# Attention layer of a four-layer GNN kernel: the numerators of tile 31 ahead of the next chunk's tile 0, and the four copies of v split around the last square

## The chip, the core and the metric

The kernel runs on one core of a Trainium2 chip. The metric is the device time of one execution in microseconds (us), lower is better. TensorE is called PE here, VectorE DVE, ScalarE ACT, GpSimd POOL and SyncE SP, as in the profile.

## What is computed

Four graph layers run one after the other on the same 4096 nodes with 128 features, each followed by a residual sum and a layer norm. The change lies in the third, the attention layer, which has 4 heads of 32 features (`adj` is 4096 x 4096; almost all of its entries are zero):

```python
def _L2_gnn_ref(x, adj_matrix, weight, att_src, att_dst, bias):
    h_prime = (x @ weight.T).reshape(n, heads, f_out)
    alpha_src = jnp.sum(h_prime * att_src, axis=-1)
    alpha_dst = jnp.sum(h_prime * att_dst, axis=-1)
    C = alpha_src[None, :, :] + alpha_dst[:, None, :]
    adj_t = adj_matrix.T[..., None]
    tau = adj_t * jnp.exp(jnp.maximum(0.2 * C, C))
    tau_sum = jnp.sum(tau, axis=1, keepdims=True)
    att_weights = tau / tau_sum
    z = jnp.einsum('mnh,nhf->mhf', adj_t * att_weights, h_prime)
    return z.reshape(n, heads * f_out) + bias

x = _layernorm(x + _L2_gnn_ref(x, adj, ...), axis=-1)
```

For every target node and head there is a denominator (the sum of `tau`) and 32 numerators (the sum of `adj * tau * h`).

## The kernel before

The attention layer works through 8 chunks `c` of 512 target nodes; a chunk goes through 32 tiles `nt` of 128 source nodes. A tile is one 128 x 512 piece of `adj` in `ring`, which SP loads in blocks of four tiles. Every engine has its own queue, written out by hand, and semaphores tie the queues together. What each does for a tile:

- **DVE** (`tau`, L1610): four instructions, one per head in the order 3, 2, 1, 0. Each reads the chunk's values v of its head, which lie in PSUM bank 0 to 3, and the tile of `adj`, and writes one of four slots of `tau`.
- **POOL** (`square`, L479): multiplies `tau` of three heads (or of two, at odd tiles and at tiles 2, 10, 18, 26) by `adj` into `tau2`.
- **ACT**: `l2_square_a` (L1142) squares the tile of `adj` into `a_sq`; `l2_square_masked` (L1149, at odd tiles and at tiles 2, 10, 18, 26 also L1152) squares `tau` of head 3 (and 2) into `tau2`. The square of `adj` for tile nt+1 stands behind the masked squares of tile nt.
- **PE**: three steps, each of one matmul on each quarter of the array's columns. A quarter is called a strip here: strip 0 writes PSUM partitions 0 to 31, strip 3 partitions 96 to 127. The denominators `l2_den` (L705 on strips 0 and 1, L706 on strip 2, L707 on strip 3) read `tau`; the low sums `l2_low_sums` (L720, L723 or L728, L724 or L730, and L737 on strip 3) read `tau2` and `a_sq`; the numerators `l2_num` (L757 on all four) read POOL's and ACT's `tau2`. The tiles 2, 10, 18 and 26 have two more matmuls (L734 and L735) in the low sums. The numerators run one tile behind, so the order is den(nt), low(nt), num(nt-1).

The last matmul of num(nt) raises `l2_mult`. It sets `tau2`, `a_sq` and `ring` slots free: POOL's product and ACT's square of tile nt+4 wait for it, and so do SP's loads. DVE's tile nt+4 waits for den(nt), which raises `l2_den_read`.

At the border of two chunks some more happens. ACT copies the next chunk's v of each head from `vnext` into its PSUM bank (`l2_live`, L1096), each as soon as DVE is done with that head's last tile. In ACT's queue the four copies stand behind the square of `adj` for tile 31, which waits for num(27), and ahead of the masked squares of tile 31. Behind the next chunk's first masked square, `l2_take` (L1106, L1107) copies the denominators (bank 5) and the low sums (bank 7) to SBUF; PE's den(0) waits for the first copy and low(0) for the second. `l2_take_numerators` (L1111) copies bank 4 behind the square of `adj` for tile 1, once num(31) of the old chunk is done. The old chunk's further tail (a transposition of its sums by L675 and L676 behind tile 2's matmuls, its norm, its projection) is mixed into the next chunk's tiles.

PE's queue at the border is: ..., low(31), num(30), den(0), low(0), num(31), den(1), low(1), num(0), ...

Of the kernel before, what the change touches and what calls it, by code (L numbers as in the profile page):

```python
# [15 lines left out]
NT = N // P  # L16
# [7 lines left out]
HEADS = 4  # L24
# [13 lines left out]
HEAD_ORDER = (3, 2, 1, 0)  # L38
MASKED = 3
LATE = NT - TPC  # L40
HALF = 2
# [12 lines left out]
def half_masked(nt):  # L54

    return nt % 2 == 1 or nt % NT in EXTRA
# [45 lines left out]
def gnn_layers_kernel(nc, adjT, adj, x_nat, x_T, wpack, cpack, rpack, out):  # L102
# [5 lines left out]
    with ctx:  # L108
# [381 lines left out]
        def _(pe):  # L490
# [170 lines left out]
            def l2_transpose_v():  # L661
                pe.wait_ge(l1_exps, 3 * NCH)
                for h in range(HEADS):
                    last = mm(bank[6][h * NT:(h + 1) * NT, 0:P], vm[:, :, h], ident[:, :], start=True, stop=True)
                last.then_inc(l2_v_tr, 1)

            def l2_tail_low(c):
                if c > 0:
                    pe.wait_ge(l2_h, c)
                else:  # L670
                    pe.wait_ge(l2_v_rows, 1)
                pe.wait_ge(l2_acc_taken, c + 1)
                for t in range(TPC):
                    at, q = t * (2 * FO + 2 * HEADS), slice(t * P, (t + 1) * P)
                    mm(bank[6][:, at:at + 2 * FO], low[:, q], sel_n, start=True, stop=True)  # L675
                    last = mm(bank[6][:, at + 2 * FO:at + 2 * FO + 2 * HEADS], agg2[:, q], sel_d,  # L676
                              start=True, stop=True)
                last.then_inc(l2_den_tr, 1)

            def l2_tail_numerators(c):  # L680
                pe.wait_ge(l2_rden, 2 * c + 2)
                transpose(bank[6], agg, l2_tail_tr)

            def l2_transpose(c):
                pe.wait_ge(l2_norm, c + 1)
                transpose(bank[6], stage, l2_tr)

            def l2_project(c):
                pe.wait_ge(l2_xt, c + 1)
                for t in range(TPC):  # L690
                    last = mm(bank[6][:, t * P:(t + 1) * P], stageT[:, t * P:(t + 1) * P], wp[:, W3N:W3N + F],
                              start=True, stop=True)
                last.then_inc(l2_h_ps, 1)

            def l2_den(c, nt, tail):

                flags = dict(start=(nt == 0), stop=(nt == NT - 1))
                slot = nt % NTAU
                if tail and nt == 0:
                    pe.wait_ge(l2_den_taken, c)  # L700
                if not tail and nt == LATE:
                    pe.wait_ge(l2_late, 1)
                pe.wait_ge(l2_tau, (c * NT + (nt + 1)) * HEADS)
                for h in range(HALF):
                    mm(bank[5][h * FO:h * FO + 1, :], en[:, nt, h:h + 1], tau[:, slot, h, :], **flags)  # L705
                mm(bank[5][HALF * FO:HALF * FO + 2, :], wd_h[:, nt, :], tau[:, slot, HALF, :], **flags)  # L706
                mm(bank[5][MASKED * FO:MASKED * FO + 3, :], wd_m[:, nt, :], tau[:, slot, MASKED, :],  # L707
                   start=(nt == 0), stop=False).then_inc(l2_den_read, 1)
# [32 lines left out]
            def l2_num(c, nt, tail):  # L741

                flags = dict(start=(nt == 0), stop=(nt == NT - 1))
                slot = nt % NTAU
                if tail and nt == 0:
                    pe.wait_ge(l2_acc_taken, c)
                pe.wait_ge(l2_sq_g, c * NT + (nt + 1))
                for h in range(HEADS):
                    if h == MASKED:
                        g = wg[:, nt * FO:(nt + 1) * FO]  # L750
                    elif h == HALF and nt in EXTRA:
                        g = wgx[:, 0, EXTRA.index(nt), :]
                    elif h == HALF and half_masked(nt):
                        g = wg_h[:, nt // 2 * FO:(nt // 2 + 1) * FO]
                    else:
                        g = gat[:, nt * P + h * FO:nt * P + (h + 1) * FO]
                    last = mm(bank[4][h * FO:(h + 1) * FO, :], g, tau2[:, slot, h, :], **flags)  # L757
                last.then_inc(l2_mult, 1)

            def l2_chunk(c, tail):  # L760
                for nt in range(NT):
                    l2_den(c, nt, tail)
                    l2_low_sums(c, nt, tail)
                    if nt > 0:
                        l2_num(c, nt - 1, tail)
                    elif tail:
                        l2_num(c - 1, NT - 1, tail)
                    if tail and nt == 2:
                        l2_tail_low(c - 1)
                    if tail and nt == 6:  # L770
                        l2_tail_numerators(c - 1)
                    if tail and nt == 16:
                        l2_transpose(c - 1)
                    if tail and nt == 18:
                        l2_project(c - 1)
                    if not tail and nt == TPB:
                        l2_transpose_v()
# [73 lines left out]
        def _(act):  # L851
# [232 lines left out]
            rstd_seed(NCH - 1, l1_var, l1_seed)  # L1084


            def l2_live(c, first=False):

                for i, h in enumerate(HEAD_ORDER):
                    if not first:  # L1090
                        act.wait_ge(l2_tau, (c * NT - 1) * HEADS + (i + 1))
                    if i == 0 and first:
                        act.wait_ge(l2_vnext, HEADS)
                    elif i == 0:
                        act.wait_ge(l2_v_in, 16 * c)
                    fn(bank[h], vnext[:, h, :], ACT.Copy).then_inc(l2_v, 1)  # L1096
# [7 lines left out]
            def l2_take(c):  # L1104
                act.wait_ge(l2_low, c + 1)
                fn(agg2[:, :], bank[5], ACT.Copy).then_inc(l2_den_taken, 1)  # L1106
                fn(low[:, :], bank[7], ACT.Copy).then_inc(l2_low_taken, 1)  # L1107

            def l2_take_numerators(c):
                act.wait_ge(l2_mult, (c + 1) * NT)  # L1110
                fn(agg[:, :], bank[4], ACT.Copy).then_inc(l2_acc_taken, 1)  # L1111
# [16 lines left out]
            def l2_keep_x(c):  # L1128
                act.wait_ge(l2_norm, c + 1)
                fn(xb[:, chunk(c)], stage[:, :], ACT.Copy).then_inc(l2_x_kept, 1)  # L1130
# [6 lines left out]
            def l2_square_a(c, nt, first):  # L1137
                if nt % TPB == 0:
                    block_loaded(act, 2, c, nt // TPB)
                if not (first and nt < NTAU):  # L1140
                    act.wait_ge(l2_mult, c * NT + (nt - NTAU + 1))
                fn(a_sq[nt % NTAU][:, :], ring[:, nt // TPB % RING, nt % TPB, :], ACT.Square).then_inc(l2_a_sq, 1)  # L1142

            def l2_square_masked(c, nt, first):
                slot = nt % NTAU
                if first and nt < NTAU:
                    act.wait_ge(kp_out[nt], 16 * NCH)
                act.wait_ge(l2_tau, (c * NT + nt) * HEADS + 1)
                fn(tau2[:, slot, MASKED, :], tau[:, slot, MASKED, :], ACT.Square).then_inc(l2_c_sq, 1)  # L1149
                if half_masked(nt):  # L1150
                    act.wait_ge(l2_tau, (c * NT + nt) * HEADS + 2)
                    fn(tau2[:, slot, HALF, :], tau[:, slot, HALF, :], ACT.Square).then_inc(l2_c_sq, 1)  # L1152

            def l2_chunk(c, tail, prepare, first=False):
                l2_square_a(c, 0, first)
                for nt in range(NT):
                    if prepare and nt == NT - 1:
                        l2_live(c + 1)
                    l2_square_masked(c, nt, first)
                    if tail and nt == 0:  # L1160
                        l2_take(c - 1)
                    if nt < NT - 1:
                        l2_square_a(c, nt + 1, first)
                    if tail and nt == 0:
                        l2_take_numerators(c - 1)
                    if tail and nt == 13:
                        l2_rstd_seed(c - 1)
                    if tail and nt == 15:
                        l2_normalise(c - 1)
                    if tail and nt == 16:  # L1170
                        l2_keep_x(c - 1)
                    if tail and nt == 17:
                        l2_keep_xt(c - 1)
                    if first and nt == TPB:
                        l2_keep_v()
                    if first and nt == 2 * TPB:
                        l2_late_constants()
# [649 lines left out]
```

## Time and profile before

| | us |
|---|---|
| median of 3 runs | 1573.13 |
| lowest and highest | 1572.71, 1574.31 |
| profiled execution, its own time | 1573.99 |
| its span, first to last instruction | 1572.2 |
| PE busy in the span | 1509.0 (96%) |
| DVE busy | 1405.1 (89%) |
| ACT busy | 1036.4 (66%) |
| POOL busy | 851.7 (54%) |

The attention layer takes about 47% of the span, from 587 to 1323 us. There are seven borders between its chunks. PE counts as busy when any strip is at work, so its busy share hides strips that stand still. A matmul of 512 columns in fp32 shows as two records that start 0.43 us apart on the same strip; records of the four strips at about the same time are merged only where they have the same form. The end of a matmul's record is modelled and reaches over the start of the next, so starts are what is read. In each chunk from 680 to 1323 us the granted clock of PE is 1.00 of its full 2.4 GHz.

### The profile page before, as it was taken

The numbers are of one execution on the slowest core, as the hardware profiler recorded it, in microseconds if no ns is written. First come the engines' busy times: TensorE is split into PE (matmuls) and PEld (weight loads), VectorE is DVE, ScalarE is ACT, GpSimd is POOL, SyncE is SP. The second block draws the span as 40 slices with busy tenths as digits, with TensorE's granted clock in tenths as the row PEclk, the third lists the DMA queues.
The fourth block names the chain that finished last, engine by engine and source line by source line (L and its number), as shares of the span: only waits on it lengthen the run. The fifth ranks groups of instructions, "written<-read, shape, count | busy, mean of one in ns | idle before, by whom it ended". The sixth has DMA issues, their size and how long they took to land.

```text
span 1572.2 us, 23821 instructions
## 1 busy us (share of the span) xinstructions
PE 1509.0 (96%) x8646; PEld 609.0 (39%) x8646; DVE 1405.1 (89%) x2033; ACT 1036.4 (66%) x1298; POOL 851.7 (54%) x303
## 2 busy tenths in 40 slices
PE   8999999899999979999999999999999999899998
PEld 3444454344444432333333333333333333444446
DVE  4677678899999989999999999999999999799895
ACT  2343435999999985555655555565555556988984
POOL 2444433011111119999999999999999995000000
PEclk9999999999999988999999999999999999999999
DMA  9878888988888842432232333223232225688881
GB/s 367 327 286 310 330 298 316 327 319 334 317 335 320 321 187 83 135 108 95 95 121 95 108 108 106 94 97 119 97 108 108 81 92 217 258 304 304 323 296 53
DMA packets 49003, 326.13 MB, mean 207 GB/s; under 512 B 5265, under 2 KB 5650, under 8 KB 10770
## 3 DMA queue, kind: packets, MB, share of 16 engines
q1 hardware_dynamic: 42720, 281.23, 49.5%
q10 hardware_dynamic: 6194, 43.61, 7.0%
q8 instruction: 68, 1.11, 0.3%
q14 instruction: 21, 0.17, 0.0%
HBM read 280.71 MB, written 44.11 MB: 207 GB/s over the span
## 4 chain that ended last, share of the span: by engine, by line
PE 68%; ACT 13%; DVE 12%; issue 5%; DMA 1%; POOL 0%; ACTq 0%; DVEq 0%; SPq 0%
PE ps L757 15%; PE ps L516 15%; PE ps L720 12%; PE ps L705 12%; PE ps L800 3%; ACT work L958 3%; DVE work L1697 2%; DVE ring L1696 2%; PE ps L825 2%; ACT work L962 2%; ACT work L952 2%; PE ps L707 1%; PE ps L737 1%; PE ps L495 1%; DVE work L1487 1%
## 5 line engine op out<-in xcount | busy, mean ns | idle before, releaser
L479 POOL TENSOR_TENSOR work<-work,ring 128x1024 f32<-128x1024 f32 (+1 forms) x256 | 708.5, 2812 | 47.5 <-DVE work L1610 33.9
L1610 DVE SCALAR_TENSOR_TENSOR work<-ps,wn,ring 128x512 f32<-128x512 f32 x1024 | 678.7, 743 | 14.3 <-ACT ps L1096 10.3
L757 PE MATMUL ps<-work,gat 128*32 128x512 f32 x1216 | 295.4, 592 | 0.0
L720 PE MATMUL ps<-work,gat 128*32 128x512 f32 x512 | 263.4, 596 | 9.9 <-ACT work L1152 7.3
L705 PE MATMUL ps<-work,en 128*1 128x512 f32 x1024 | 266.0, 595 | 1.6 <-DVE work L1610 1.6
L737 PE MATMUL ps<-ring,wd_a 128*3 128x512 f32 x512 | 263.2, 596 | 0.0
L707 PE MATMUL ps<-work,wd_m 128*3 128x512 f32 x512 | 263.1, 596 | 0.0
L706 PE MATMUL ps<-work,wd_h 128*2 128x512 f32 x512 | 263.1, 596 | 0.0
L757 PE MATMUL ps<-work,wp 128*32 128x512 f32 x512 | 261.3, 592 | 0.0
L516 PE MATMUL ps<-ring,xa 128*128 128x512 f32 x512 | 228.4, 602 | 5.2 <-DMA ring<-in_adjT_dram 5.0
L516 PE MATMUL ps<-ring,xb 128*128 128x512 f32 x512 | 231.2, 603 | 0.0
L800 PE MATMUL ps<-work,xt 128*128 128x512 f32 x448 | 198.5, 601 | 7.4 <-ACT work L1209 4.4
L1142 ACT ACTIVATE t<-ring 128x512 f32<-128x512 f32 x128 | 80.7, 630 | 157.9 <-PE ps L757 157.9
L462 POOL TENSOR_TENSOR xa<-stage,bc 128x512 f32 (+1 forms) x8 | 38.9, 4860 | 265.6 <-DVE stage L1341 265.6
L1149 ACT ACTIVATE work<-work 128x512 f32<-128x512 f32 x256 | 157.7, 616 | 2.0 <-DVE work L1610 2.0
L516 PEld LDWEIGHTS ps<-ring,xa 128*128 128x128 f32 x512 | 96.7, 193 | 120.5 <-issue 115.4
L516 PEld LDWEIGHTS ps<-ring,xb 128*128 128x128 f32 x512 | 97.6, 194 | 115.2 <-issue 115.2
L724 PE MATMUL ps<-work,attd 128*32 128x512 f32 x256 | 131.8, 596 | 0.0
L757 PE MATMUL ps<-work,t 128*32 128x512 f32 x256 | 130.7, 592 | 0.0
L800 PEld LDWEIGHTS ps<-work,xt 128*128 128x128 f32 x448 | 84.8, 192 | 113.9 <-issue 101.2
L757 PEld LDWEIGHTS ps<-work,gat 128*32 128x32 f32 x1216 | 68.6, 110 | 141.0 <-issue 126.3
L720 PEld LDWEIGHTS ps<-work,gat 128*32 128x32 f32 x512 | 54.6, 110 | 158.4 <-issue 120.8
(267 smaller groups left out, 2933.7 us busy)
## 6 DMA issues: line engine op xcount, KB each, us to landing
ring<-in_adjT_dram SPq DMA_DIRECT2D x152, 1024.0 KB, 7.0
ring<-in_adj_dram SPq DMA_DIRECT2D x64, 1024.0 KB, 4.8
s_kept<-work ACTq DMA_DIRECT2D x40, 1024.0 KB, 7.9
work<-s_kept SPq DMA_DIRECT2D x40, 1024.0 KB, 5.0
vnext<-v_rows SPq DMA_DIRECT2D x7, 1024.0 KB, 9.9
out_dram<-stage SPq DMA_DIRECT2D x7, 256.0 KB, 5.5
xt<-in_x_T_dram ACTq DMA_DIRECT2D x1, 1536.0 KB, 7.2
xa<-in_x_nat_dram SPq DMA_DIRECT2D x1, 1024.0 KB, 12.4
```

Source lines behind the costliest of these rows:

```text
L479: nc.gpsimd.tensor_tensor(tau2[:, nt % NTAU, 0:k, :], tau[:, nt % NTAU, 0:k, :], a.unsqueeze(1).broadcast_to([P, k, CH]), ALU.mult).then_i ...
L516: last = mm(to, x[:, jt * P:(jt + 1) * P], ring[:, b % RING, t, :], start=(jt == 0), stop=(jt == NT - 1))
L705: mm(bank[5][h * FO:h * FO + 1, :], en[:, nt, h:h + 1], tau[:, slot, h, :], **flags)
L706: mm(bank[5][HALF * FO:HALF * FO + 2, :], wd_h[:, nt, :], tau[:, slot, HALF, :], **flags)
L707: mm(bank[5][MASKED * FO:MASKED * FO + 3, :], wd_m[:, nt, :], tau[:, slot, MASKED, :], start=(nt == 0), stop=False).then_inc(l2_den_read, 1)
L720: mm(bank[7][0:FO, :], g_m, tau2[:, slot, MASKED, :], **flags)
L724: mm(bank[7][2 * FO:3 * FO, :], neg_h[:, nt // 2 * FO:(nt // 2 + 1) * FO], tau2[:, slot, HALF, :], start=False, stop=(nt == NT - 1))
L737: last = mm(bank[5][MASKED * FO:MASKED * FO + 3, :], wd_a[:, nt, :], a, start=False, stop=(nt == NT - 1))
L757: last = mm(bank[4][h * FO:(h + 1) * FO, :], g, tau2[:, slot, h, :], **flags)
L800: last = mm(sum_bank(c), xt[:, jt * P:(jt + 1) * P], inv[:, b, t * CH:(t + 1) * CH], start=(b == order[0] and t == 0), stop=(b == order[-1 ...
L1149: fn(tau2[:, slot, MASKED, :], tau[:, slot, MASKED, :], ACT.Square).then_inc(l2_c_sq, 1)
L1610: v.scalar_tensor_tensor(out=tau[:, nt % NTAU, h, :], in0=bank[h], scalar=wn[:, nt, h:h + 1], in1=a, op1=ALU.mult, op0=ALU.is_lt if h == M ...
```

## The change

Two orders change, both at the border of two chunks; no instruction is added or removed.

On PE, the numerators of the old chunk's tile 31 are issued ahead of the new chunk's den(0) and low(0), and no longer behind them. On ACT, two of the four copies of v (of the heads 3 and 2) are issued ahead of the square of `adj` for tile 31; the other two (heads 1 and 0) stay between that square and the masked squares of tile 31.

```diff
             def l2_chunk(c, tail):
                 for nt in range(NT):
+                    if tail and nt == 0:
+                        l2_num(c - 1, NT - 1, tail)
                     l2_den(c, nt, tail)
                     l2_low_sums(c, nt, tail)
                     if nt > 0:
                         l2_num(c, nt - 1, tail)
-                    elif tail:
-                        l2_num(c - 1, NT - 1, tail)
...
-            def l2_live(c, first=False):
-
-                for i, h in enumerate(HEAD_ORDER):
+            def l2_live(c, first=False, begin=0, end=HEADS):
+
+                for i, h in list(enumerate(HEAD_ORDER))[begin:end]:
                     if not first:
                         act.wait_ge(l2_tau, (c * NT - 1) * HEADS + (i + 1))
...
                 for nt in range(NT):
                     if prepare and nt == NT - 1:
-                        l2_live(c + 1)
+                        l2_live(c + 1, begin=HALF)
                     l2_square_masked(c, nt, first)
                     if tail and nt == 0:
                         l2_take(c - 1)
+                    if prepare and nt == NT - 2:
+                        l2_live(c + 1, end=HALF)
                     if nt < NT - 1:
                         l2_square_a(c, nt + 1, first)
```

PE's queue at the first border, before. The first row is the last matmul of num(30); then follow den(0), low(0) and num(31):

```order
L757 MATMUL ps<-work,wp 32x512
L705 MATMUL ps<-work,en 1x512 x2
L706 MATMUL ps<-work,wd_h 2x512
L707 MATMUL ps<-work,wd_m 3x512
L720 MATMUL ps<-work,gat 32x512
L728 MATMUL ps<-rows,gat 32x512
L730 MATMUL ps<-t,gat 32x512
L737 MATMUL ps<-ring,wd_a 3x512
L757 MATMUL ps<-work,gat 32x512 x2
L757 MATMUL ps<-work,t 32x512
L757 MATMUL ps<-work,wp 32x512
```

The same place after the change:

```order
L757 MATMUL ps<-work,wp 32x512
L757 MATMUL ps<-work,gat 32x512 x2
L757 MATMUL ps<-work,t 32x512
L757 MATMUL ps<-work,wp 32x512
L705 MATMUL ps<-work,en 1x512 x2
L706 MATMUL ps<-work,wd_h 2x512
L707 MATMUL ps<-work,wd_m 3x512
L720 MATMUL ps<-work,gat 32x512
L728 MATMUL ps<-rows,gat 32x512
L730 MATMUL ps<-t,gat 32x512
L737 MATMUL ps<-ring,wd_a 3x512
```

The four matmuls of num(31) moved over the eight of den(0) and low(0).

ACT's queue at the same border, as one piece of the difference. L1149 ahead of it is the masked square of tile 30, L1142 on `a_sq` the square of `adj` for tile 31, L1096 the copies of v, L1149 and L1152 behind them the masked squares of tile 31:

```order
 L1149 ACTIVATE work<-work 128x512
-L1142 ACTIVATE a_sq<-ring 128x512
-L1096 ACTIVATE ps<-vnext 128x512 x4
-L1149 ACTIVATE work<-work 128x512
-L1152 ACTIVATE work<-work 128x512
-L1187 UNCONDITIONAL_BRANCH
-L1187 ISA
+L1096 ACTIVATE ps<-vnext 128x512 x2
+L1142 ACTIVATE a_sq<-ring 128x512
+L1096 ACTIVATE ps<-vnext 128x512 x2
+L1149 ACTIVATE work<-work 128x512
+L1152 ACTIVATE work<-work 128x512
```

Two of the four copies moved over the square of `adj`; the rest of the rows keeps its order.

## Rows read from the trace of the kernel before

**Rows 1.** Busy time by engine in one chunk: us, each engine, clock, DMA share, GB/s.

```profile
864.00:956.00 92.00, 91.11 (x820) 29.02 (x816) 89.84 (x150) 53.47 (x101) 88.84 (x33) 1.00 0.31 104
```

**Rows 2.** Waits of the whole run: us in total, times, longest.

```profile
DVE work L1610 <- ACT ps L1096: 10.3, 7, 2.7
...
PE ps L720 <- ACT work L1152: 7.3, 8, 1.1
...
PEld ps L705 <- ACT agg L1106: 5.2, 7, 0.7
```

**Rows 3.** Timeline of PE at two borders: start, us, line, operands [idle <-releaser].

```profile
864.51 0.60 PE L705 MATMUL ps<-work,en 128*1 128x512 f32 x2
...
954.54 0.60 PE L757 MATMUL ps<-work,gat 128*32 128x512 f32 x2
...
954.59 0.59 PE L737 MATMUL ps<-ring,wd_a 128*3 128x512 f32 x1
...
955.45 0.59 PE L757 MATMUL ps<-work,wp 128*32 128x512 f32 x1
...
956.29 0.60 PE L705 MATMUL ps<-work,en 128*1 128x512 f32 x2
...
957.31 0.59 PE L737 MATMUL ps<-ring,wd_a 128*3 128x512 f32 x1
...
958.17 0.59 PE L757 MATMUL ps<-work,wp 128*32 128x512 f32 x1
...
960.96 0.62 PE L720 MATMUL ps<-work,gat 128*32 128x512 f32 x1 [0.89 <-ACT work L1152]
...
960.98 1.02 PE L737 MATMUL ps<-ring,wd_a 128*3 128x512 f32 x2
```

**Rows 4.** Timeline of ACT at the second of these borders.

```profile
946.74 0.62 ACT L1149 ACTIVATE work<-work 128x512 f32<-128x512 f32 x1
948.78 0.63 ACT L1142 ACTIVATE a_sq<-ring 128x512 f32<-128x512 f32 x1 [1.42 <-PE ps L757]
949.32 2.14 ACT L1096 ACTIVATE ps<-vnext 128x512 f32<-128x512 f32 x4
...
955.64 0.60 ACT L1106 ACTIVATE agg<-ps 128x512 f32<-128x512 f32 x1 [2.07 <-PE ps L737]
...
956.62 0.63 ACT L1142 ACTIVATE t<-ring 128x512 f32<-128x512 f32 x1
959.27 0.60 ACT L1111 ACTIVATE agg<-ps 128x512 f32<-128x512 f32 x1 [2.03 <-PE ps L757]
...
960.29 0.62 ACT L1152 ACTIVATE work<-work 128x512 f32<-128x512 f32 x1
```

**Rows 5.** Timeline of DVE in the chunk between them.

```profile
888.56 2.73 DVE L1610 SCALAR_TENSOR_TENSOR work<-ps,wn,ring 128x512 f32<-128x512 f32 x4 [0.37 <-PE ps L707]
...
949.93 12.60 DVE L1610 SCALAR_TENSOR_TENSOR work<-ps,wn,ring 128x512 f32<-128x512 f32 x19 [1.26 <-ACT ps L1096]
```

**Rows 6.** Timeline of POOL: tile 0 at the first border, a chunk's waits, single tiles.

```profile
678.40 3.49 POOL L479 TENSOR_TENSOR work<-work,ring 128x1536 f32<-128x1536 f32 x1
...
879.30 16.37 POOL L479 TENSOR_TENSOR work<-work,ring 128x1536 f32<-128x1536 f32 x6 [1.87 <-PE ps L757]
896.81 66.60 POOL L479 TENSOR_TENSOR work<-work,ring 128x1536 f32<-128x1536 f32 x24 [1.14 <-DVE work L1610]
...
941.28 3.49 POOL L479 TENSOR_TENSOR work<-work,ring 128x1536 f32<-128x1536 f32 x1
...
947.09 3.48 POOL L479 TENSOR_TENSOR work<-work,ring 128x1536 f32<-128x1536 f32 x1
...
950.54 2.39 POOL L479 TENSOR_TENSOR work<-work,ring 128x1024 f32<-128x1024 f32 x1
```

**Rows 7.** Timeline of PE behind tile 2: last numerators on a strip, then full-width matmuls.

```profile
873.96 0.59 PE L757 MATMUL ps<-work,wp 128*32 128x512 f32 x1
874.49 0.43 PE L675 MATMUL ps<-wp,t 128*128 128x64 f32 x2
```

## The prediction

> **What bounds the kernel now.** I read the busy time of one chunk first, then the waits, then each engine's timeline across one border. In a chunk PE is busy 91.11 of 92 us, DVE 89.84, POOL 88.84, ACT 53.47 [rows 1]. Three engines are nearly full, so a gain on one lasts only as far as the next allows. Tile 0's den starts at 864.51 and again at 956.29 [rows 3]: a chunk takes 91.78 us. Who paces whom shows in the waits inside a chunk. POOL waits for PE once, 1.87 us at tile 6, and for DVE once, 1.14 us at tile 12 [rows 6]. DVE waits for PE's den reads once, 0.37 us at tile 11, and for ACT's copies of v once, 1.26 us at the border [rows 5]. PE waits for nobody inside a chunk; it stands still only at the border. So PE is the pacemaker. Without their waits the cycle of DVE would be 91.78 - 1.26 - 0.37 = 90.15 us, that of POOL 91.78 - 1.87 - 1.14 = 88.77 us. The busy share of PE hides what the border costs, since it counts a moment as busy when any strip works. I therefore follow strip 3, the last in each step. A matmul occupies a strip for 0.86 us (den(0) at 956.29 to low(0) at about 957.15; the two records are 0.43 us apart).
>
> **The border on strip 3 before.** low(31) starts at 954.59, num(30) at 955.45, so the strip is free at 956.31. den(0) starts with its group at 956.29, low(0) at 957.31 (0.14 late: it waits for the square that ACT starts at 956.62), num(31) at 958.17, den(1) 0.86 later at 959.03, low(1) at 960.98 instead of 959.89 [rows 3]. The last gap, 1.09 us, is a chain through ACT: num(31) ends, ACT copies bank 4 at 959.27, then squares tile 1's tau; the last square starts at 960.29 [rows 4], and 0.67 us later, at 960.96, low(1) begins [rows 3]. In the whole run PE waits 8 times on this line for L1152, 7.3 us in total [rows 2]. The loss on strip 3 is 0.14 + 1.09 = 1.23 us per border. Strip 0 loses more: it had run one matmul ahead (num(30) on it started at 954.54, with low(31) on strip 3, so it was free at 955.40) and stood until den(0) at 956.29, which waited for the copy that ACT started at 955.64 and that needs low(31) complete [rows 3, 4].
>
> **What the change does on PE.** It moves four matmuls and adds none, so only the waits count. num(31) needs POOL's tile 31, which starts at 950.54 and takes 2.39 us, done at 952.93 [rows 6]. Strip 0 can take num(31) at 955.40, strip 3 at 956.31. Then on strip 3: den(0) 957.17, low(0) 958.03, den(1) 958.89, low(1) 959.75. Each wait on the way is now met before strip 3 needs it. den(0) is released at 956.29 as before, 0.88 us early; low(0) at about 957.30, 0.73 us early. For low(1) the chain through ACT starts sooner: before, num(31) on strip 3 started at 958.17 and ACT's copy at 959.27, 1.10 us behind; now 956.31 + 1.10 = 957.41, which is after ACT's square of 956.62 + 0.63, so ACT is free. The last square follows 1.02 us behind the copy's start, as before (959.27 to 960.29), and PE 0.67 us behind that: 957.41 + 1.02 + 0.67 = 959.10, 0.65 us before strip 3 asks. So low(1) starts at 959.75 instead of 960.98 on strip 3: 1.23 us gained. On strip 0 low(1) moves from 960.96 to 959.10, 1.86 us. Which counts? Behind tile 2 the full-width matmuls of the tail start at 874.49, just when the last strip's numerators (873.96 plus 0.43) leave off [rows 7]. A strip that is ahead waits there; strip 3 sets the time. I take 1.23 us.
>
> The Trainium skill (TensorEngine Tiling (Array Packing), Key Properties) says that the strips are independent but that changing the tiling mode drains the engine. The rows agree, and it is why strip 0's larger gain is not carried past tile 2; without a drain the sum would go up to strip 0's figure.
>
> **What the change does on ACT and DVE.** A PE chunk of 91.78 - 1.23 = 90.55 us would outrun a DVE that keeps its pause at the border: 90.15 + 1.26 = 91.41 us. So the second half of the change is needed. Before, all four copies stood behind the square of adj that waits for num(27) until 948.78, and they started at 949.32, 0.52 us apart, though DVE had finished its tile 31 at 949.93 - 1.26 = 948.67 [rows 4, 5]. Now heads 3 and 2 are copied when ACT leaves tile 30's square (started at 946.74, the next 0.52 us on: about 947.3 and 947.8); DVE is done with head 3 at about 946.7 and head 2 at about 947.4 (a head takes 2.73 us / 4, with the last ending at 948.67), so neither copy waits long. The square still starts at 948.78, so what PE needs of it is not late. Heads 1 and 0 are copied from 949.30 and 949.82. DVE starts tile 0 at about 948.65, head 2 at 949.3, and wants head 1 at 949.97; before, it began 0.61 us behind a copy's start (949.32 to 949.93), so head 1 is ready at 949.91 and head 0 at 950.43, wanted at 950.6. That is just enough, and 0.40 us of room (90.55 - 90.15) stands behind it. The masked squares of tile 31 end about 1 us earlier than before. SP and POOL lose nothing: their waits on l2_mult for tile 31 come sooner, and low(31), the last reader of the old block, stays ahead of num(31).
>
> POOL, at 88.77 us, fits into 90.55. Its tile 6 waits for num(2), 1.23 us sooner, so of its 1.87 us 0.64 are left.
>
> **Sum.** Seven borders x 1.23 = 8.6 us. Nothing else changes, and what follows the attention layer starts from its last matmuls, so it shifts as a whole. The profiled execution took 1573.99 us around a span of 1572.2; it would take 1565.4. It stands 0.86 us above the median of 1573.13, so the median forecast is 1564.5 us, 0.55% less. 0.2% is about what a measurement of this kernel can tell from no change.
>
> **Rivals.**
> - *DVE keeps most of its pause*, since heads 1 and 0 still stand behind a square that PE releases at 948.78, with only 0.06 us of room. For it: that row. Against it: 0.40 us of room in the cycle. If the whole pause stayed, a chunk would take 91.41 us and the gain be 7 x 0.37 = 2.6 us: 1570.5 us. Half way, 1567.5. Chance 0.10, for the two together.
> - *Strip 0's gain counts*: 7 x 1.86 = 13.0, so 1560.1 us. Against it: [rows 7]. Chance 0.03.
> - *The wait only moves*: low(1) or a later step waits for another engine by as much as it gained, for instance because ACT's queue is held up by something that the copies now precede. 1573 us. Chance 0.05; every engine showed room above.
> - *Slower: POOL's tile 31 gates den(0).* PE's queue is in order, so with num(31) in front, den(0) and low(0) wait for POOL too. The point from which strip 3 suffers is POOL's end later than 956.31; the gain is gone at 957.54, 4.6 us later than 952.93. At the first border POOL is nearer: it begins tile 0 at 678.40, so tile 31 is done, while strip 3 wants num(31) at 956.31 - 3 x 91.78 = 680.97, 2.6 us later. DVE now works through what was its pause, beside POOL's tiles 30 and 31. If that slowed POOL by 5.6 us, each border would cost 1 us: 1580 us. Against it: POOL took 3.48 us at 947.09, beside the pause, and 3.49 at 941.28 without one [rows 6]. Chance 0.04.
>
> POOL's ends are the weakest readings here. The Trainium skill (Perfetto Trace Analysis, GPSIMD Instruction) calls a GPSIMD span unreliable and asks for the spacing of starts; the next tile starting without a wait at 678.40 bears the reading out, so it leaves the chance of the last rival small.
>
> **How the numbers follow.** The forecast has 0.78, the rivals 0.10, 0.03, 0.05 and 0.04. The forecast alone, with runs that spread by about 0.8 us and ends of 1.1 to 1.35 us a border, reaches from 1562.5 to 1566.5. To leave out no more than 2 in 10 with my sizes uncertain, I take in half of the first rival: 1562.0 to 1569.0. Faster by over 0.2% (below 1570.0) holds the forecast, strip 0 and about half of the first rival: 0.86. Within 0.2%: 0.10. Slower: 0.04.
>
> **What the profile after would show.** DVE's 1.26 us wait for L1096 gone at all seven borders. PE's wait for ACT L1152 at low(1) (0.89 us in its row) gone. Chunks of 90.5 us between two den(0). L1111 starting about 1.9 us sooner behind L1106. POOL's wait at tile 6 down to 0.6 us, DVE's at tile 11 still there. It is wrong if a wait for L479 stands ahead of num(31), if chunks take 91.4 with DVE waiting for L1096, or if the layers around the attention change length.

## The result and the profile after

| | before | after |
|---|---|---|
| median of the runs, us | 1572.92 (4 runs) | 1563.17 (4 runs) |
| lowest and highest, us | 1571.02, 1574.31 | 1562.55, 1564.15 |
| ratio, 95% interval | | 0.9928 [0.9911, 0.9945] |
| profiled execution, its own time, us | 1573.99 | 1564.15 |
| its span, us | 1572.2 | 1562.3 |

The kernel is faster. The medians differ by 9.75 us (0.62%), the ratio says 0.72%; on the 1572.92 us of before it gives 1561.6 us. A second comparison with five rounds, told below, gave 0.9938 [0.9926, 0.9950] and a median of 1563.59 us. I had forecast 1564.5 us: the direction and the rough size held, but all of these lie below it, and the first ratio lies below the range's lower end of 1562.0. The miss is narrow: on the same 1572.92 us the ratio's interval reaches from 1558.9 to 1564.3 us, and the second ratio gives 1563.2 us, inside the range.

The timeline of PE at the same two borders answers to [rows 3]; the columns are the same here and in all timelines below:

```profile
862.05 0.60 PE L705 MATMUL ps<-work,en 128*1 128x512 f32 x2
...
950.84 0.59 PE L737 MATMUL ps<-ring,wd_a 128*3 128x512 f32 x1
...
951.69 0.59 PE L757 MATMUL ps<-work,wp 128*32 128x512 f32 x1
...
952.54 0.60 PE L705 MATMUL ps<-work,en 128*1 128x512 f32 x2
952.55 0.59 PE L757 MATMUL ps<-work,wp 128*32 128x512 f32 x1
...
953.41 0.59 PE L707 MATMUL ps<-work,wd_m 128*3 128x512 f32 x1
...
954.27 0.59 PE L737 MATMUL ps<-ring,wd_a 128*3 128x512 f32 x1
...
955.13 0.59 PE L707 MATMUL ps<-work,wd_m 128*3 128x512 f32 x1
...
955.30 0.62 PE L720 MATMUL ps<-work,gat 128*32 128x512 f32 x1
...
955.99 0.59 PE L737 MATMUL ps<-ring,wd_a 128*3 128x512 f32 x1
```

On strip 3 the steps now follow each other without a gap, 0.86 us apart: low(31) at 950.84, num(30), num(31) at 952.55, den(0), low(0) at 954.27, den(1), low(1) at 955.99. From low(31) to low(1) it takes 5.15 us instead of 960.98 - 954.59 = 6.39. Strip 0 is still one matmul ahead and gets low(1) at 955.30. From den(0) to den(0) a chunk takes 952.54 - 862.05 = 90.49 us instead of 91.78.

ACT at this border, which answers to [rows 4]:

```profile
943.51 1.10 ACT L1096 ACTIVATE ps<-vnext 128x512 f32<-128x512 f32 x2
945.03 0.63 ACT L1142 ACTIVATE a_sq<-ring 128x512 f32<-128x512 f32 x1 [0.42 <-PE ps L757]
945.56 1.10 ACT L1096 ACTIVATE ps<-vnext 128x512 f32<-128x512 f32 x2
...
951.89 0.60 ACT L1106 ACTIVATE agg<-ps 128x512 f32<-128x512 f32 x1 [3.11 <-PE ps L737]
...
953.61 0.60 ACT L1111 ACTIVATE agg<-ps 128x512 f32<-128x512 f32 x1
954.10 0.62 ACT L1149 ACTIVATE work<-work 128x512 f32<-128x512 f32 x1
954.62 0.62 ACT L1152 ACTIVATE work<-work 128x512 f32<-128x512 f32 x1
```

The copy of bank 4 (L1111) starts 1.72 us behind that of bank 5 (L1106), before 3.63 us; the last square at 954.62 releases low(1) 0.68 us later. The square of adj still waits for PE.

DVE and POOL, which answer to [rows 5] and [rows 6]:

```profile
884.81 2.73 DVE L1612 SCALAR_TENSOR_TENSOR work<-ps,wn,ring 128x512 f32<-128x512 f32 x4 [0.37 <-PE ps L707]
...
923.76 31.73 DVE L1612 SCALAR_TENSOR_TENSOR work<-ps,wn,ring 128x512 f32<-128x512 f32 x48
```

```profile
875.55 16.35 POOL L479 TENSOR_TENSOR work<-work,ring 128x1536 f32<-128x1536 f32 x6 [0.60 <-PE ps L757]
893.06 64.20 POOL L479 TENSOR_TENSOR work<-work,ring 128x1536 f32<-128x1536 f32 x23 [1.17 <-DVE work L1612]
```

DVE goes over this border in one run of 48 instructions; the pause is gone. At the first border it is not: before, DVE waited 2.72 us there, and now it waits twice, 0.66 and 0.65 us. These two are all its waits for L1096 in the run. PE's wait for L1152 is gone at all seven borders; the one that is left stands inside the first chunk, at 609.8 us, as before. In us in total, times, longest:

```profile
DVE work L1612 <- ACT ps L1096: 1.3, 2, 0.7
PE ps L720 <- ACT work L1152: 1.1, 1, 1.1
```

DVE's wait at tile 11 is what it was, and POOL's wait at tile 6 fell from 1.87 to 0.60 us.

Where the 9.9 us of span went, from the windows view, with each execution cut near the first den and the last num of the attention layer. The columns are those of [rows 1]. First before, then after:

```profile
588.00:1324.00 736.00, 725.90 (x6504) 231.53 (x6504) 719.06 (x1170) 422.84 (x794) 709.68 (x257) 0.99 0.31 103
1324.00:1572.20 248.20, 232.97 (x644) 116.56 (x640) 203.13 (x264) 200.22 (x142) 0.00 (x0) 0.98 0.70 265
```

```profile
588.00:1315.00 727.00, 723.16 (x6504) 239.47 (x6504) 718.97 (x1170) 422.56 (x794) 711.33 (x257) 0.99 0.31 104
1315.00:1562.30 247.30, 233.78 (x644) 116.70 (x640) 202.99 (x264) 200.21 (x142) 0.00 (x0) 0.98 0.70 265
```

The first den starts at 588.21 and 588.19 us, so nothing was gained ahead of it. The last num starts 8.92 us earlier. The remaining 1.0 us was gained behind the attention layer, where the change touches nothing.

### The profile page after: what moved, and what is told of

The parts are those of the page before. It is cut to its first block, busy times and chain, and to the rows that moved or that the text cites. A ratio compares the mean times of both kernels' runs of the same rounds, so it can differ in the third digit from the quotient of the medians.

```text
span 1562.3 us, 23821 instructions
## 1 busy us (share of the span) xinstructions
PE 1505.0 (96%) x8646; PEld 616.2 (39%) x8646; DVE 1404.9 (90%) x2033; ACT 1036.5 (66%) x1298; POOL 853.3 (55%) x303
## 4 chain that ended last, share of the span: by engine, by line
PE 69%; DVE 13%; ACT 12%; issue 4%; DMA 1%; POOL 0%; DVEq 0%; ACTq 0%; SPq 0%
PE ps L516 16%; PE ps L757 15%; PE ps L705 12%; PE ps L720 11%; PE ps L800 3%; ACT work L958 3%; DVE work L1699 2%; DVE ring L1698 2%; PE ps L825 2%; ACT work L962 1%; ACT work L952 1%; PE ps L706 1%; DMA ring<-in_adjT_dram 1%; DVE work L1489 1%; PE ps L495 1%
## 5 line engine op out<-in xcount | busy, mean ns | idle before, releaser
L737 PE MATMUL ps<-ring,wd_a 128*3 128x512 f32 x512 | 263.2, 596 | 0.0
L707 PE MATMUL ps<-work,wd_m 128*3 128x512 f32 x512 | 263.2, 596 | 0.0
L1142 ACT ACTIVATE t<-ring 128x512 f32<-128x512 f32 x128 | 80.7, 630 | 162.3 <-PE ps L757 162.3
L1149 ACT ACTIVATE work<-work 128x512 f32<-128x512 f32 x256 | 157.8, 616 | 2.0 <-DVE work L1612 2.0
```

What stands on the lines that cost most here:

```text
L737: last = mm(bank[5][MASKED * FO:MASKED * FO + 3, :], wd_a[:, nt, :], a, start=False, stop=(nt == NT - 1))
```

## The experiments

Chunk lengths are read from den(0) to den(0) of two neighbouring chunks. Two executions of one kernel agree in them within 0.02 us, while their whole times differ by a us or more.

**The PE half alone.** The edit is the first hunk of the diff; the copies of v stay together.

> Only the PE half of the change: num(31) ahead of den(0) and low(0); the four copies of v stay together behind the square of adj for tile 31. Theory (PE's strip 3 loses 1.23 us a border to the order, and DVE's pause of 1.26 us at the border becomes the next bound): DVE's cycle with its pause is 90.15 + 1.26 = 91.41 us, so a chunk takes 91.4 us instead of 91.78 and the kernel gains 7 x 0.37 = 2.6 us, about 1570.3 us; DVE's wait for PE at tile 11 is gone, its wait for the copies stays. Rival (the ACT half is not needed, DVE's pause would shrink by itself because the square that it hangs on waits for PE, and PE is earlier): chunks of 90.5 us, about 1564 us. Rival (num(31) in front costs as much as it gives): 1573 us.

Measured: ratio 0.9939 [0.9923, 0.9954], median 1564.61 us.

```profile
952.89 0.60 PE L705 MATMUL ps<-work,en 128*1 128x512 f32 x2
...
1043.39 0.60 PE L705 MATMUL ps<-work,en 128*1 128x512 f32 x2
```

```profile
946.53 4.04 DVE L1610 SCALAR_TENSOR_TENSOR work<-ps,wn,ring 128x512 f32<-128x512 f32 x6 [0.63 <-ACT ps L1096]
```

A chunk takes 90.50 us, the same as with both halves. So my theory fell and its first rival holds. DVE's pause did not stay at 1.26 us; it shrank to 0.63, and the waits at tiles 6 and 11 went away. PE reached the end of the layer 726.74 us after its start, with both halves 726.78.

**The ACT half alone.** The edit is the other two hunks.

> Only the ACT half of the change: two copies of v ahead of the square of adj for tile 31, PE's order as before. Theory (PE is the pacemaker): the border on PE is unchanged, den(0) to den(0) stays at 91.78 us, the time at 1573 us; DVE's 1.26 us at the border turn up as a wait for PE's den reads elsewhere, at tile 11, which grows from 0.37 to about 1.6 us. Rival (DVE bounds the chunk): up to 7 x 1.26 = 8.8 us less, 1564 us.

Measured: ratio 0.9996 [0.9985, 1.0008], median 1572.68 us; a chunk takes 91.79 us. As expected, no gain.

```profile
954.92 0.60 PE L705 MATMUL ps<-work,en 128*1 128x512 f32 x2
...
1046.71 0.60 PE L705 MATMUL ps<-work,en 128*1 128x512 f32 x2
```

DVE crosses the border without a pause and then stands still for the same time, though one wait earlier than I had said, in front of the tail's first step behind tile 6, which needs PE's L676:

```profile
875.24 0.17 DVE L1547 TENSOR_TENSOR dsum<-vm,ps 128x16 f32<-128x16 f32 x1 [1.26 <-PE ps L676]
...
887.19 2.73 DVE L1612 SCALAR_TENSOR_TENSOR work<-ps,wn,ring 128x512 f32<-128x512 f32 x4 [0.37 <-PE ps L707]
```

**All four copies ahead of the square.**

```diff
-                    if prepare and nt == NT - 1:
-                        l2_live(c + 1, begin=HALF)
                     l2_square_masked(c, nt, first)
...
                     if prepare and nt == NT - 2:
-                        l2_live(c + 1, end=HALF)
+                        l2_live(c + 1, end=4)
```

> As the changed kernel, but all four copies of v stand ahead of the square of adj for tile 31. Theory (the room of 0.06 us for head 1 and 0.40 us in DVE's cycle is enough with two copies, and PE is the bound): no gain over the changed kernel, 1563 to 1564 us. The square of tile 31 then waits for DVE's last head, done 0.1 us before PE releases the square (948.67 against 948.78 before), and for two more copies, so it starts about 0.5 us later; low(30) on strip 0 wanted it 1.7 us after its end, so PE does not notice. Rival (DVE still loses time to copies 3 and 4 behind the square): some tenths of a us a chunk less, up to 2 us in all. Rival (the square of adj gates PE): slower, above 1565 us.

Measured: ratio 0.9933 [0.9914, 0.9952], median 1563.94 us; a chunk takes 1045.12 - 954.63 = 90.49 us. The square of adj started 6.96 us ahead of den(0), in the changed kernel 7.51, so it came 0.55 us later, and PE did not notice. All four copies in front, two or none: the chunk is the same on PE.

**The chain through ACT cut in the kernel before.**

```diff
                     l2_square_masked(c, nt, first)
+                    if tail and nt == 1:
+                        l2_take_numerators(c - 1)
...
-                    if tail and nt == 0:
-                        l2_take_numerators(c - 1)
```

> The kernel before with one other edit: ACT copies bank 4 (the numerators) behind the masked squares of tile 1 instead of ahead of them, so low(1) no longer hangs on num(31). PE's order and the copies of v are as before. Theory (of the 1.23 us that strip 3 loses at a border, 1.09 is the chain num(31), copy of bank 4, squares of tile 1, low(1)): low(1) on strip 3 starts straight behind den(1), a chunk takes 91.78 - 1.09 = 90.7 us, and the kernel gains 7 x 1.09 = 7.6 us, about 1565.5 us. Rival (what counts is that strip 0 runs one matmul ahead over the border, which this edit does not give): less than half of that gain, above 1569 us.

Measured: ratio 0.9949 [0.9931, 0.9967], median 1565.48 us; a chunk takes 90.69 us.

```profile
951.44 0.60 PE L705 MATMUL ps<-work,en 128*1 128x512 f32 x2
...
1042.13 0.60 PE L705 MATMUL ps<-work,en 128*1 128x512 f32 x2
```

```profile
954.42 0.60 ACT L1111 ACTIVATE agg<-ps 128x512 f32<-128x512 f32 x1 [0.98 <-PE ps L757]
```

The copy of bank 4 now waits behind the squares, and low(1) no longer waits for it. This gives 1.09 us a border without any change of PE's order. The chain was the larger part of the loss.

**The chain made longer.** One or three more copies of bank 4 ahead of the real one, each ended before the next starts:

```diff
+                for _ in range(1):
+                    o.step(fn(agg[:, :], bank[4], ACT.Copy))
+                    o.settle()
                 fn(agg[:, :], bank[4], ACT.Copy).then_inc(l2_acc_taken, 1)
```

In the kernel before:

> The kernel before with one more copy of bank 4 on ACT, 0.6 us, which ends before the real one starts: the chain behind num(31) becomes about 0.65 us longer. Theory (the chain is bare in the kernel before): low(1) comes 0.65 us later at each border, chunks of 92.4 us, 7 x 0.65 = 4.6 us more. Rival (the chain has room): no change in the chunk.

In the changed kernel, with one and with three:

> The same extra copy in the changed kernel. There the chain releases low(1) at 955.30 on strip 0 while strip 3 takes it at 955.99, so it has 0.69 us of room by strip 3 and none by strip 0. Theory (strip 3 sets the time): 0.65 us more stay inside the room, chunks stay at 90.5 us. Rival (strip 0 counts): chunks of 91.1 us.

> Three extra copies of bank 4 in the changed kernel, 3 x 0.65 = 1.95 us. Theory (room of 0.69 us): 1.26 us a border are bare, chunks of 91.8 us, about the time of the kernel before. Rival (strip 0 counts): 90.5 + 1.95 = 92.4 us a chunk.

Measured, one execution each, so the chunks are the measure:

| | extra copies | a chunk, us | den(0) at |
|---|---|---|---|
| before | 0 | 91.78 | 864.51, 956.29 |
| before | 1 | 92.42 | 959.05, 1051.47 |
| after | 0 | 90.49 | 862.05, 952.54 |
| after | 1 | 90.50 | 952.79, 1043.29 |
| after | 3 | 91.77 | 958.34, 1050.11 |

With one extra copy in the changed kernel, low(1) starts late on strip 0 and meets strip 3 just as it comes free (den(1) on it started at 955.37):

```profile
956.17 0.62 PE L720 MATMUL ps<-work,gat 128*32 128x512 f32 x1
...
956.23 0.59 PE L737 MATMUL ps<-ring,wd_a 128*3 128x512 f32 x1
```

Strip 0's lead over strip 3 fell from 0.69 to 0.06 us, and the chunk changed by 0.01. The room is what strip 3 leaves; beyond it every us counts in full (1.95 - 0.69 = 1.26 forecast for three copies, 1.28 measured).

**One stage further: less work for PE.** The list of tiles whose head 2 is split goes from (2, 10, 18, 26) to (10, 18, 26), with the constants of tile 2 set as those of an unsplit tile.

```diff
-EXTRA = (2, 10, 18, 26)
-PLAIN = ((0, NT, 4), (6, NT, 8))
+EXTRA = (10, 18, 26)
+PLAIN = ((0, NT, 4), (2, 3, 1), (6, NT, 8))
...
-                    v.tensor_copy(wd_h[:, a:LATE:d, 0:1], en[:, a:LATE:d, HALF:HALF + 1])
+                    v.tensor_copy(wd_h[:, a:min(b, LATE):d, 0:1], en[:, a:min(b, LATE):d, HALF:HALF + 1])
```

> The changed kernel with tile 2 taken out of the list of tiles whose head 2 is split (2, 10, 18, 26): PE has two matmuls fewer a chunk, on strips 2 and 3, ACT one square fewer, POOL multiplies three heads instead of two at tile 2 (about 1.1 us more). Theory (after the change DVE is only 0.4 us a chunk behind PE): PE's chunk falls by 0.86 to 89.65 us, POOL's work rises to 88.77 + 1.1 = 89.9, DVE's own 90.15 us become the bound, so the gain over the changed kernel is about 0.35 us in each of 8 chunks, 2 to 3 us in all: 1560.5 to 1561 us, DVE never waiting for PE. Rival (DVE's waits hide no room, PE alone counts): 8 x 0.86 = 6.9 us, 1556.5 us. Rival (POOL becomes the bound through its waits): no gain or slower, 1563 us or more.

Measured: ratio 0.9905 [0.9889, 0.9922], median 1558.27 us; a chunk takes 1037.06 - 947.43 = 89.63 us. The gain over the changed kernel is PE's full 0.86 us a chunk, 7.1 us in the attention layer of the two traces (of which 0.2 us are a clock at half for a shorter time at its start); the medians, which come from two comparisons, differ by 4.9 us. So the rival that counts PE alone holds in the chunks. My bound of 90.15 us for DVE was too high: here, where it waits for nobody, the starts of its tiles 0 are 89.78 us apart. That is more than PE's 89.63, and DVE did not hold PE up only because it started ahead: in the third chunk its tile 0 starts 7.53 us before PE's den(0), in the last 6.82. A layer of eight chunks ends before this lead is used up.

> The same kernel as extra3, beside the next one on the same chip. Both theories: chunks of about 89.6 us on PE, 1557 to 1559 us.

> As extra3, but the four copies of v stay together behind the square of adj for tile 31, as in the kernel before: what the ACT half is worth where DVE has next to no room (in extra3 its steps add up to 89.78 us a chunk against PE's 89.64). Theory (DVE's pause at the border is no work of DVE's, it only hangs on PE's num(27) through the square, so it shrinks to nothing when DVE is late): chunks as in extra3, within 0.1 us, the time the same within 0.1%. Rival (the copies cost DVE a fixed part of its pause, 0.3 to 0.7 us a border): chunks of 90.1 to 90.5 us, 2 to 6 us slower than extra3.

Measured in one comparison: 0.9905 [0.9890, 0.9919] with the split copies, 0.9906 [0.9892, 0.9921] with the four together; medians 1558.65 and 1558.90 us. Chunks of 89.64 us in both (1041.80 - 952.16 without the split). The rival is out. The split does show once, in the last chunk of the version without it: there DVE's lead over den(0) was 5.43 us instead of 6.79, and the last numerators waited for POOL. The attention layer took 721.06 us without the split and 719.89 with it, one trace each.

```profile
PE ps L757 <- POOL work L479: 0.9, 1, 0.9
```

**The changed kernel and its PE half once more.**

> The changed kernel once more, timed against the kernel before in five rounds, to tell how much of the 0.72% that the first comparison gave belongs to the change. Theory (the attention layer gives 1.285 us a border, 8.9 us in all, and the rest of the difference comes from stretches at half clock in the other layers, which fall differently in each execution): a ratio of 1 - 8.9 / 1573 = 0.9943, with an interval that holds it, and in the trace the attention layer again 726.8 us long from its first den to its last num. Rival (the change also shortens something outside the attention layer): 0.993 or less, and the layer behind it about 1 us shorter than in the kernel before in this trace too.

> The PE half alone once more, in the same comparison. Theory: the ACT half is worth nothing in time, the attention layer takes 726.7 to 726.8 us and the two ratios agree within 0.1%. Rival (the ACT half is worth a little that the first comparison was too coarse for): the attention layer is longer than in the changed kernel.

Measured: 0.9938 [0.9926, 0.9950] with both halves (median 1563.59 us), 0.9943 [0.9930, 0.9956] with the PE half (1565.58 us). The attention layer takes 726.56 and 726.00 us, where the theories had 726.7 to 726.8. It begins in a stretch in which PE's granted clock is at half: the first 9.9 us of the layer in the first trace of the changed kernel, 9.5 and 8.4 us in these two, and they are shorter by about half of the difference. The theory's 0.9943 lies inside both intervals, and the ACT half is again not seen. But the layer behind took 247.32 us in this trace too, so the trace alone would allow the rival; the next section says what else bears on it.

## Why the prediction was right or wrong

**Right: PE as pacemaker and the loss on strip 3.** The forecast put low(1) 1.23 us earlier on strip 3 of the border of rows 3. It went from 6.39 to 5.15 us behind low(31), 1.24 us. Each wait on the way was where it was said: the last square 1.01 us behind L1111's start, low(1) 0.68 us behind that, strip 3 0.69 us later (forecast 0.65). The two terms were told apart: the chain through ACT alone gives 1.09 us.

**Right: which strip counts.** Strip 0 gained more than strip 3, and the single extra copy took that away without cost. The lead ends where the full-width L675 follows the strips: it starts at 961.23 instead of 966.27, and from there on all of PE is 5.04 us earlier, on whichever strip. The Trainium skill (TensorEngine Tiling (Array Packing), Key Properties) says that a change of the tiling mode drains the engine. The traces agree.

**Wrong: "the second half of the change is needed".** This was the step that set a DVE "that keeps its pause" at 90.15 + 1.26 = 91.41 us, and with it the first rival. The pause was no work of DVE's. It was a wait for the copies, they stood behind a square, and the square waited for PE's num(27). A wait that another engine's pace sets shrinks when that engine gets faster, so it must not be added to DVE's cycle. The PE half alone gave 90.50 us a chunk, 1564.6 us where this step had led me to 1570.3, and the ACT half alone gave nothing. The 90.15 was also too high, since I took only the two waits that the timeline marks. From tile 6 to tile 7 DVE took 3.61 us before and 3.43 where it waits for nobody: 0.18 us that no row marks. The two marked waits are short by nearly 0.1 us each: from tile 31 to tile 0 it took 3.98 us against 2.63, which is 1.35 and not 1.26; from tile 10 to tile 11 3.09 against 2.63, which is 0.46 and not 0.37. Its work is 89.78 us. Neither error moved the central forecast, but that was luck: the change has both halves. They made a rival of 0.10 that was none, and stretched the range upward. The sign that went with this step, DVE's wait for L1096 gone at all seven borders, held at six; at the first 1.31 of 2.72 us are left.

**Wrong: the sum, above all the term that it put at nothing.** "Seven borders x 1.23 = 8.6 us" was one term; "Nothing else changes", with all that follows the attention layer shifting as a whole, was the other. The profiled executions show 9.9 us: 8.9 in the attention layer and 1.0 behind it. That a layer around the attention changed length was also one of the forecast's own signs of being wrong.

The first term was a little small. The traces show 7 x 1.29 = 9.0 us, less 0.1 in the first chunk, which now takes 92.87 us from den(0) to den(0) instead of 92.72. The missing 0.05 us a border lies at tile 2: on strip 3 everything from low(1) on comes 5.00 us earlier than before, and everything behind L735 5.04 us earlier (959.42 against 964.46 for the L737 after it). Before, each of the two records of L735 starts 0.45 us behind the record ahead of it on strip 3; now it is 0.43 both times. All strips started this step abreast before, and strip 0 is 0.66 us ahead now. Whether that is the cause is not shown: with the chain cut, strip 0 is 0.2 us ahead, and both steps take 0.45.

The second term is in the clock. Behind the attention layer the traces show stretches in which PE's granted clock is half, 1.2 GHz:

```profile
1355.60:1362.50 6.90, 5.44 (x7) 2.35 (x8) 5.96 (x3) 6.87 (x4) 0.00 (x0) 0.51 0.25 103
```

```profile
1318.30:1321.80 3.50, 3.50 (x5) 1.42 (x5) 2.58 (x5) 3.50 (x2) 0.00 (x0) 0.51 1.03 433
1349.10:1352.50 3.40, 3.40 (x5) 1.33 (x4) 2.46 (x2) 3.37 (x3) 0.00 (x0) 0.50 0.00 0
```

The first row is the kernel before, the other two the changed one. In both executions PE stood still for 4.1 us, until 1357.06 and until 1348.14. The stretch of 6.9 us began in this standstill, and 5.4 us of it lie behind 1357.06, where PE works without a pause; the one of 3.4 us began 1.0 us behind the standstill and lies in such work as a whole. The 2.0 us more at half clock are the 1.0 us. The stretch at 1318.3, which the kernel before does not have, cost nothing: PE fell 1.7 us behind in it and got that back at its next wait, for a load of `s_kept`, which was so much shorter (first before, then after):

```profile
PE ps L800 <- DMA work<-s_kept: 2.5, 1, 2.5
```

```profile
PE ps L800 <- DMA work<-s_kept: 0.7, 1, 0.7
```

The ACT half alone, whose chunks are as long as before, has the two short stretches too, and the layer behind took 247.4 us in it; the kernel with the chain cut, which is fast, has the single one of 6.8 and 248.6. The PE half alone took 247.3 us behind the attention layer in its first trace and 249.8 in its second. So one and the same kernel can have either. Both traces of the changed kernel have 247.3, and that the change has no part at all in this is not shown. In front of the attention layer, where all of these kernels are the same, its first den came between 586.7 and 591.4 us. I had counted a spread of 0.8 us for all this, and the lower end of 1562.0 was too tight by that. The first ratio stands for 11.3 us, 1.4 more than the profiled pair; no trace shows where these lie, and in the second comparison, with 9.8 us, they are not there.

**The other rivals.** POOL's tile 31 did not gate den(0): it ended at 949.13, and num(31) on strip 0 started at 951.65, 2.5 us later, as read before. No wait moved to another place on PE.

## What to carry to other kernels

A wait belongs to the engine whose pace sets it: before a pause is added to an engine's cycle, follow its releaser back, and if the chain ends on the engine that is about to get faster, the pause shrinks with it (1.26 us became 0.63 here). When an engine's parts run side by side, follow the part that is last at the next point where all must meet; a busy share of 99% hid 1.2 us a border here. Such a loss can be mended on another engine than the one that shows it: moving one copy in ACT's queue gave 1.09 of PE's 1.29 us.

## What the runs showed of the hardware that was not expected

- PE's matmuls on different strips do not start in the order of the queue. At tile 26 of the chunk in front of the border L734 (strip 2) is issued ahead of L735 (strip 3), but strip 2 still has L730 to do, and L735 starts 0.85 us sooner (kernel before):

```profile
940.82 0.59 PE L730 MATMUL ps<-a_sq,gat 128*32 128x512 f32 x1
940.83 0.61 PE L735 MATMUL ps<-t,gat 128*32 128x512 f32 x1
...
941.68 0.59 PE L734 MATMUL ps<-work,wd 128*32 128x512 f32 x1
```

  The Trainium skill (TensorE: Matmul & The Clock Gate, The mechanism) calls matmuls strictly first in, first out in start and end. These rows differ, and the measurement decides.
- The records of a matmul on a strip do not always come 0.43 us apart: at tile 2 in the kernel before, those on strip 3 start at 963.13, 963.58 and 964.03 us (L707, L735, L735), 0.45 apart. These steps are the 0.05 us a border named above; why they are longer is not shown.
- What a stretch at half clock costs depends on where it falls: in the last layer 3.5 us of it in front of a wait for a load cost nothing, and 2.0 us more of it, where PE works without a pause, cost 1.0.
- DVE can lose time in which the profile marks no wait: its step over tile 6 shrank from 3.61 to 3.43 us, with none marked at either.
- The layer behind the attention took 247.3 and 249.8 us in two executions of one kernel (the PE half alone), by where and how long PE's granted clock was at half, with 3.4 or 6.8 us in one piece. That is as much as a quarter of what the change gave.
